# Cross-attention of four batches a core: the order of the last batch's instructions on TensorE, ScalarE and VectorE

## The chip, the cores and the metric

The kernel runs on all 8 cores of one Trainium2 chip, four batches of 32 on each core. The cores don't exchange data. The metric is the device time in microseconds of the slowest core.

## The reference

For each batch, `x` is 128 x 320 and `ctx_768` is 128 x 192; its last 4 rows (`ca`) are kept apart from the other 124 (`enc`).

```python
query = x @ Wq;  keyt = enc @ Wk;  valt = enc @ Wv
hs = mha(query, keyt, valt)                      # 8 heads of 40, over 124 keys
ca_q1 = einsum('btc,th->bch', ca, Wq_ca)[:, indices, :]
ca_hs1 = mha(ca_q1, x, x)                        # over 128 keys
ca_hs2 = mha(ca_hs1 @ Wq, ca @ Wk_ca, ca @ Wv_ca)  # over 4 keys
out = (hs + ca_hs2) @ Wout + b_out + x
```

## The kernel before

It is written by hand for five engines, each with its own list of instructions in program order; semaphores order the engines against each other. An engine works through its list strictly as it is written, and an instruction whose semaphore isn't there yet holds up all that stand behind it. A batch has three attentions. **A** is the first (`hs`), **B** the second (`ca_hs1`) and **C** the third (`ca_hs2`). Heads are taken in pairs; the even head of a pair lies in partition rows 0 to 63 and the odd one in rows 64 to 127, and a "half" `u` (0 or 1) is the four even or the four odd heads. Each half has its own bank of scores (`s_bank`) and of transposed scores (`t_bank`).

The steps of a batch `b`, with the engine and the tile that the profile shows:

- `scores_B` (TensorE, `s_bank`), `max_B` (VectorE, `maxB`), `high_maxima` and `low_maxima` (VectorE, `max_parts`), `transpose_maxima` (TensorE), `fill_queries` (VectorE, `c_full`), `shifted_scores_B` (TensorE L593, `t_bank`), `exp_B` (ScalarE, `pB`), `apply_probs_B` (TensorE L606, `b_bank`), `copy_out_B` (ScalarE, `outT`).
- `scores_A` (TensorE L636, `s_bank`), `max_A` and `shift_A` (VectorE, `maxA`, `shift`), `transpose_scores_A` (TensorE L645, `t_bank`), `exp_A` (ScalarE, `pA` and `p_hi`), `split_probs_A` (the low part `p_lo`, by GpSimd in the first three batches and by VectorE in the last), `apply_probs_A` (TensorE L661, `a_bank`, 20 products for each half), `sums_A` and `normalise_A` (VectorE, `recA`, `hs`).
- `scores_C` (TensorE L614, `b_bank`), `sums_C`, `weigh_shares_C`, `add_shares_C`, `max_C`, `shift_C` (VectorE, `recB`, `shares`, `s3`, `max3`, `sh3`), `exp_C` (ScalarE, `p3`), `add_probs_C`, `invert_sums_C`, `normalise_C` (VectorE, `sum3`, `rec3`, `p3n`), `transpose_probs_C` (TensorE L625), `copy_probs_C` (ScalarE, `p3T`), `low_probs_C` (VectorE, `p3T`).
- `transpose_hs` (TensorE L674), `round_hs` (ScalarE, `o_h`), `low_hs` (VectorE, `o_l` and `o_h`), `put_out_high` (TensorE L690 and L691, four products), `put_out_low` (L697 and L699, four products), `put_out_C` (L706, one product), `add_residual` (VectorE, `y`), then a DMA of `y` issued by SyncE.

The profile leaves numbers out of names, so `s3` reads `s`, `sh3` reads `sh`, `p3` reads `p`, `rec3` reads `rec` and `sum3` reads `sum` there. GpSimd splits the values (`v_res`, `v_lo`) and adds the bias to the residual (`xb`, L439, `add_bias`).

The work of one batch runs over into the next: the end of attention A of batch `b - 1`, its attention C from `weigh_shares_C` on, and its output are done during batch `b`. For the last batch (`b = 3`) there is nothing behind it, so its list, written apart from the loop, mixes the rest of batch 2 with batch 3 and ends with both outputs. The three lists that the change touches are those for the last batch in the blocks of TensorE, ScalarE and VectorE. The helpers are the same before and after. Waits that matter here: `transpose_probs_C` waits for `p3n`; `apply_probs_A(b, u)` for `p_lo` of that half; `sums_C` for `scores_C`; `round_hs` for `transpose_hs`; `low_hs` for `round_hs`; `put_out_low` for `low_hs`.

Of the kernel before, what the change touches and what calls it, by code (L numbers as in the profile page):

```python
# [301 lines left out]
def xattn_kernel(nc, x, xT, cT, c_rows, caT, wq, wk, wv, wkca, wvca, wqT, wout, bias, const, out, vw_parts):  # L302
# [3 lines left out]
    with ctx:  # L306
# [160 lines left out]
        def _(pe):  # L467
# [129 lines left out]
            def apply_probs_B(b):  # L597

                pe.wait_ge(s.expB_made, 2 * (b + 1))
                pe.wait_ge(s.x_loaded[b], 16)  # L600
                pe.wait_ge(s.c_filled, b + 1)
                if b == 0:
                    pe.wait_ge(s.g_placed, 3)
                for ch in range(PAIRS):
                    for u in range(2):
                        last = mm(m.b_bank[slot_rows(u), ch * S:(ch + 1) * S], m.x[:, b, 2 * ch + u, :],  # L606
                                  m.pB[:, u, ch, :], start=True, stop=True)
                last.then_inc(s.pvB_made, 1)

            def scores_C(b):  # L610

                pe.wait_ge(s.outT_copied, b + 1)
                for ch in range(PAIRS):
                    last = mm(m.b_bank[:, ch * 2 * SUMS:(ch + 1) * 2 * SUMS], m.outT[:, ch * S:(ch + 1) * S],  # L614
                              m.g[:, b, ch, :, :].rearrange("p j n -> p (j n)"), start=True, stop=True)
                last.then_inc(s.shares_made, 1)

            def transpose_probs_C(b):
                pe.wait_ge(s.p3n_made, b + 1)
                if b < B - 2:  # L620
                    pe.wait_ge(s.hs_made, b + 1)
                else:
                    pe.wait_ge(s.shifted, 2 * B - 1)
                    pe.wait_ge(s.p3T_split, b)
                nc.tensor.transpose(p3T_bank[b][0:NP3, 384:512], m.p3n[:, :], m.ident[:, :]).then_inc(s.p3T_made, 1)  # L625

            def scores_A(b, slots):

                pe.wait_ge(s.qT_copied, b + 1)
                pe.wait_ge(s.k_copied, 2 * (b // 2) + 2)  # L630
                at = (b % 2) * S
                for ch in range(PAIRS):
                    for u in slots:
                        if ch == 0:
                            pe.wait_ge(s.maxB_made, 2 * b + u + 1)
                        last = mm(m.s_bank[u][:, ch * SE:(ch + 1) * SE], m.qT[slot_rows(u), b % 2, ch, :],  # L636
                                  m.kT[slot_rows(u), b // 2, ch, at:at + SE], start=True, stop=True)
                        if ch == PAIRS - 1:
                            last.then_inc(s.sA_made, 1)

            def transpose_scores_A(b, u):
                pe.wait_ge(s.shifted, 2 * b + u + 1)
                pe.wait_ge(s.expB_made, 2 * b + u + 1)
                for ch in range(PAIRS):
                    last = nc.tensor.transpose(m.t_bank[u][0:SE, ch * S:(ch + 1) * S], m.shift[:, u, ch, :],  # L645
                                               m.ident[:, :])
                last.then_inc(s.tA_made, 1)

            def apply_probs_A(b, u):
                pe.wait_ge(s.p_split, 2 * b + u + 1)  # L650
                if u == 0:
                    pe.wait_ge(s.v_split, b + 1)
                    wait(pe, s.hs_made, b)
                    wait(pe, s.p3T_split, min(b, B - 2))
                    if b == 0:
                        pe.wait_ge(s.vw_split, 1)
                pairs = ((m.p_hi, m.v_hi), (m.p_hi, m.v_mid), (m.p_hi, m.v_lo), (m.p_lo, m.v_hi), (m.p_lo, m.v_mid))
                for ch in range(PAIRS):
                    h = 2 * ch + u
                    for n, (p, val) in enumerate(pairs):  # L660
                        last = mm(m.a_bank[:, h * (D + 1):(h + 1) * (D + 1)], p[0:SE, u, ch, :],  # L661
                                  val[0:SE, b % 2, h, :], start=(n == 0), stop=(n == len(pairs) - 1))
                last.then_inc(s.pvA_made, 1)

            def transpose_hs(b):
                pe.wait_ge(s.hs_made, b + 1)
                if b < B - 1:
                    wait(pe, s.y_added, b)
                    pe.wait_ge(s.k_copied, min(b + 3, 4))
                else:  # L670
                    pe.wait_ge(s.v_copied, B)
                bank = hsT_bank[b]
                for k in range(NX):
                    last = nc.tensor.transpose(bank[:, k * S:(k + 1) * S], whole_chunk(m.hs[:, :], k), m.ident[:, :])  # L674
                last.then_inc(s.oT_made, 1)
# [89 lines left out]
            scores_B(b)  # L765
            project_values(b)
            apply_probs_A(b - 1, 0)
            scores_A(b, [0])
            transpose_maxima(b)
            apply_probs_A(b - 1, 1)  # L770
            shifted_scores_B(b)
            scores_A(b, [1])
            transpose_scores_A(b, 0)
            apply_probs_B(b)
            transpose_scores_A(b, 1)
            transpose_hs(b - 1)
            transpose_probs_C(b - 1)
            scores_C(b)
            apply_probs_A(b, 0)
            apply_probs_A(b, 1)  # L780
            put_out_high(b - 1)
            transpose_hs(b)
            put_out_low(b - 1)
            put_out_C(b - 1)
            transpose_probs_C(b)
            put_out_high(b)
            put_out_low(b)
# [3 lines left out]
        def _(act):  # L791
# [168 lines left out]
            exp_B(b, 1)  # L960
            exp_C(b - 1)
            exp_A(b, 0)
            copy_out_B(b)
            exp_A(b, 1)
            copy_probs_C(b - 1)
            round_hs(b - 1)
            exp_C(b)
            round_hs(b)
            copy_probs_C(b)
# [2 lines left out]
        def _(dve):  # L972
# [101 lines left out]
            def max_A(b, u):  # L1074
                find_max(scores_of_A(u), m.maxA[:, u, :], s.sA_made, s.maxA_made, 2 * b + u + 1)
# [182 lines left out]
            b = B - 1  # L1258
            max_B(b, 1)
            high_maxima(b)  # L1260
            weigh_shares_C(b - 1)
            low_maxima(b)
            add_shares_C(b - 1)
            fill_queries(b)
            max_A(b, 0)
            max_C(b - 1)
            shift_A(b, 0)
            shift_C(b - 1)
            max_A(b, 1)
            sums_A(b - 1)  # L1270
            shift_A(b, 1)
            add_probs_C(b - 1)
            normalise_A(b - 1)
            invert_sums_C(b - 1)
            normalise_C(b - 1)
            split_probs_A(b, 0)
            split_probs_A(b, 1)
            sums_C(b)
            weigh_shares_C(b)
            add_shares_C(b)  # L1280
            sums_A(b)
            max_C(b)
            normalise_A(b)
            shift_C(b)
            low_hs(b - 1)
            add_probs_C(b)
            low_probs_C(b - 1)
            invert_sums_C(b)
            normalise_C(b)
            low_hs(b)  # L1290
            low_probs_C(b)
            add_residual(b - 1)
            add_residual(b)


# [80 lines left out]
```

## Time and profile before

| what | value |
|---|---|
| time, median of 3 runs | 74.49 us (74.48 to 74.76) |
| the profiled execution's own time | 74.45 us |
| its span on the slowest core (core 1) | 72.6 us |
| spans of the eight cores | 71.3 to 72.6 us |
| busy, TensorE products | 64.2 us (88% of the span), 620 |
| busy, VectorE | 50.8 us (70%), 142 instructions |
| busy, ScalarE | 41.2 us (57%), 97 |
| busy, GpSimd | 26.9 us (37%), 47 |

The span is from the first to the last instruction of a core; the time lies 1.85 us above it. All rows below are of core 1. A row of the time order gives the start, how long the instructions took together, the engine, the line, the operation and the tiles. TensorE's rows overlap, as products are pipelined, so the distance between two starts tells what one cost. An fp32 product is two passes, and counts x2.

### The profile page before, as it was taken

To read this page: it belongs to the slowest core of one execution; us is meant where nothing else is said; L and a number is where in the kernel's file an instruction comes from. 1 tells how busy PE (TensorE), PEld (TensorE's weight loads), DVE (VectorE), ACT (ScalarE), POOL (GpSimd) and SP (SyncE) were. 2 spreads that over 40 slices of the span, in tenths; PEclk is the share of its full clock that TensorE was granted. 3 is DMA by queue.
4 is the path that set the end of the run, shared out by engine and by line. 5 is a ranking of instruction groups with operands and counts; after the bars stand their busy time and mean duration, and the time that the engine had idled before them with its cause. 6 is when DMAs were issued, how large, how long until landed. Compare 5 with 4: busy or idle time off the path is not lost.

```text
span 72.6 us, 1731 instructions; the slowest of 8 cores (71.3 to 72.6 us)
## 1 busy us (share of the span) xinstructions
PE 64.2 (88%) x620; PEld 53.6 (74%) x620; DVE 50.8 (70%) x142; ACT 41.2 (57%) x97; POOL 26.9 (37%) x47
## 2 busy tenths in 40 slices
PE   4978636999999999899999999999999998996940
PEld 1325216998899998798977998978997996893720
DVE  3063249375769998409999833999957899799950
ACT  5252448535093858997359973439990477823100
POOL 5995000000647210288490476354066466000000
PEclk9999999999999999999999999999999999999996
DMA  0968999999982000005162002000003000000023
GB/s 5 234 143 260 286 240 241 259 288 295 384 320 78 5 0 0 0 0 179 29 170 86 0 0 99 0 0 0 0 0 98 6 0 0 0 9 0 0 74 107
DMA packets 4608, 7.07 MB, mean 97 GB/s; under 512 B 840, under 2 KB 3016, under 8 KB 4600
## 3 DMA queue, kind: packets, MB, share of 16 engines
q1 hardware_dynamic: 4600, 6.96, 33.4%
q8 instruction: 5, 0.08, 0.5%
q14 instruction: 3, 0.02, 0.2%
HBM read 5.98 MB, written 0.98 MB: 96 GB/s over the span
## 4 chain that ended last, share of the span: by engine, by line
PE 55%; DVE 21%; DMA 10%; issue 4%; SPq 3%; ACT 2%; DVEq 0%
DMA wk<-in_wk 10%; PE s_bank L636 6%; PE r L473 5%; PE t_bank L645 4%; PE r L537 4%; DVE maxA L1047 4%; PE a_bank L661 4%; PE b_bank L614 3%; PE r L474 3%; PE b_bank L606 3%; DVE shift L1080 3%; PE a_bank L548 2%; PE s_bank L575 2%; SPq L340 2%; PE r L476 2%
## 5 line engine op out<-in xcount | busy, mean ns | idle before, releaser
L445 POOL TENSOR_TENSOR p_lo<-pA,p_hi 124x512 f16<-124x512 f32 x6 | 7.0, 1165 | 11.6 <-ACT p_hi L856 10.6
L1047 DVE TENSOR_REDUCE maxB<-s_bank 128x4 f32<-128x512 f32 x8 | 5.3, 679 | 2.2 <-PE s_bank L575 2.1
L419 POOL TENSOR_TENSOR x_l<-xT,x_h 128x256 fp32r<-128x256 f32 x3 | 2.2, 732 | 11.8 <-ACT x_h L793 11.6
L1047 DVE TENSOR_REDUCE maxA<-s_bank 128x4 f32<-128x496 f32 x8 | 5.3, 664 | 1.0 <-PE s_bank L636 1.0
L636 PE MATMUL s_bank<-kT,qT 64*128 64x124 f32 x64 | 5.7, 284 | 0.0
L848 ACT ACTIVATE pB<-t_bank 128x512 f32<-128x512 f32 x8 | 4.3, 592 | 2.0 <-PE t_bank L593 2.0
L1080 DVE TENSOR_TENSOR shift<-s_bank,maxA 128x496 f32<-128x496 f32 x8 | 5.4, 670 | 0.0
L645 PE MATMUL t_bank<-ident,shift 128*124 128x128 f32 x32 | 4.9, 276 | 0.3 <-DVE shift L1080 0.3
L636 PEld LDWEIGHTS s_bank<-kT,qT 64*128 64x128 f32 x64 | 4.8, 187 | 0.3 <-issue 0.2
L1025 DVE SCALAR_TENSOR_TENSOR m_st<-r,const 128x512 bf16<-128x512 f32 x4 | 3.0, 751 | 2.9 <-PE r L537 2.8
L853 ACT ACTIVATE pA<-t_bank 124x512 f32<-124x512 f32 x8 | 4.7, 592 | 0.3 <-PE t_bank L645 0.3
L856 ACT ACTIVATE p_hi<-t_bank 124x512 f16<-124x512 f32 x8 | 4.8, 597 | 0.0
L432 POOL TENSOR_TENSOR v_lo<-v_res,v_mid 124x320 bf16<-124x320 f32 x4 | 3.1, 772 | 3.9 <-ACT v_mid L793 3.9
L711 PE MATMUL s_bank<-warm 128*128 128x512 bf16 x8 | 3.6, 631 | 1.0 <-DVE warm L974 1.0
L429 POOL TENSOR_TENSOR v_res<-v_nat,v_hi 124x320 f32<-124x320 f32 x4 | 3.1, 769 | 3.7 <-ACT v_nat L793 3.6
L661 PE MATMUL a_bank<-v_hi,p_hi 124*128 124x41 bf16 x32 | 4.4, 182 | 0.0
L606 PE MATMUL b_bank<-pB,x 128*64 128x128 f32 x64 | 4.4, 278 | 0.0
L661 PE MATMUL a_bank<-v_mid,p_lo 124*128 124x41 bf16 x32 | 4.4, 181 | 0.0
L661 PE MATMUL a_bank<-v_hi,p_lo 124*128 124x41 bf16 x32 | 4.4, 180 | 0.0
L661 PE MATMUL a_bank<-v_lo,p_hi 124*128 124x41 bf16 x32 | 4.4, 180 | 0.0
L661 PE MATMUL a_bank<-v_mid,p_hi 124*128 124x41 bf16 x32 | 4.4, 180 | 0.0
L645 PEld LDWEIGHTS t_bank<-ident,shift 128*124 128x124 f32 x32 | 3.6, 139 | 0.6 <-DVE shift L1080 0.5
(192 smaller groups left out, 214.7 us busy)
## 6 DMA issues: line engine op xcount, KB each, us to landing
x<-in_x SPq DMA_DIRECT2D x4, 256.0 KB, 9.6
xT<-in_xT SPq DMA_DIRECT2D x4, 192.0 KB, 8.3
out<-y SPq DMA_DIRECT2D x4, 160.0 KB, 1.9
wq<-in_wq SPq DMA_DIRECT2D x3, 176.0 KB, 4.3
cT<-in_cT SPq DMA_DIRECT2D x2, 256.0 KB, 7.8
wqT<-in_wqT SPq DMA_DIRECT2D x1, 512.0 KB, 7.2
wout<-in_wout SPq DMA_DIRECT2D x1, 480.0 KB, 9.4
vw<-vw_parts SPq DMA_DIRECT2D x3, 160.0 KB, 3.1
```

Source lines behind the costliest of these rows:

```text
L445: g.tensor_tensor(m.p_lo[0:SE, u, :, :], m.pA[0:SE, u, :, :], m.p_hi[0:SE, u, :, :], ALU.subtract).then_inc(s.p_split, 1)
L473: mm(dst, act_h(k), w_h[:, k, :], start=(k == 0), stop=False)
L606: last = mm(m.b_bank[slot_rows(u), ch * S:(ch + 1) * S], m.x[:, b, 2 * ch + u, :], m.pB[:, u, ch, :], start=True, stop=True)
L636: last = mm(m.s_bank[u][:, ch * SE:(ch + 1) * SE], m.qT[slot_rows(u), b % 2, ch, :], m.kT[slot_rows(u), b // 2, ch, at:at + SE], start=Tru ...
L645: last = nc.tensor.transpose(m.t_bank[u][0:SE, ch * S:(ch + 1) * S], m.shift[:, u, ch, :], m.ident[:, :])
L661: last = mm(m.a_bank[:, h * (D + 1):(h + 1) * (D + 1)], p[0:SE, u, ch, :], val[0:SE, b % 2, h, :], start=(n == 0), stop=(n == len(pairs) - 1))
L711: mm(m.s_bank[0][:, :], m.warm[:, :], m.warm[:, 0:1].to_broadcast([128, 512]), start=True, stop=True)
L848: nc.scalar.activation(m.pB[:, u, :, :], blocks(m.t_bank[u], S, PAIRS), ACT.Exp).then_inc(s.expB_made, 1)
L853: nc.scalar.activation(m.pA[0:SE, u, :, :], blocks(m.t_bank[u], SE, PAIRS), ACT.Exp).then_inc(s.expA_made, 1)
L856: nc.scalar.activation(m.p_hi[0:SE, u, :, :], blocks(m.t_bank[u], SE, PAIRS), ACT.Exp).then_inc(s.p_hi_made, 1)
L1047: v.tensor_reduce(dst, scores, AX.X, ALU.max).then_inc(sem, 1)
L1080: v.tensor_tensor(m.shift[:, u, :, :], scores_of_A(u), over(m.maxA[:, u, :], SE), ALU.subtract).then_inc(s.shifted, 1)
```

## The change

Only the order for the last batch changes, in three lists. On TensorE, the scores of attention A are made for both halves in one call; the transpose of `hs` of batch 2, the transpose of its probabilities of C and the first four products of its output come earlier; `scores_C` of batch 3 stands behind the first half of `apply_probs_A` and no longer ahead of it; the rest of batch 2's output stands ahead of `transpose_hs(3)`. On ScalarE `round_hs(2)` moves ahead of `copy_out_B(3)`. VectorE's list is ordered anew.

```diff
@@ TensorE, b = 3
-            scores_A(b, [0])
+            scores_A(b, range(2))
             transpose_maxima(b)
             apply_probs_A(b - 1, 1)
             shifted_scores_B(b)
-            scores_A(b, [1])
             transpose_scores_A(b, 0)
+            transpose_hs(b - 1)
             apply_probs_B(b)
             transpose_scores_A(b, 1)
-            transpose_hs(b - 1)
             transpose_probs_C(b - 1)
+            put_out_high(b - 1)
+            apply_probs_A(b, 0)
             scores_C(b)
-            apply_probs_A(b, 0)
             apply_probs_A(b, 1)
-            put_out_high(b - 1)
-            transpose_hs(b)
             put_out_low(b - 1)
             put_out_C(b - 1)
+            transpose_hs(b)
@@ ScalarE, b = 3
             exp_A(b, 0)
+            round_hs(b - 1)
             copy_out_B(b)
             exp_A(b, 1)
             copy_probs_C(b - 1)
-            round_hs(b - 1)
@@ VectorE, b = 3
             high_maxima(b)
+            low_maxima(b)
             weigh_shares_C(b - 1)
-            low_maxima(b)
             add_shares_C(b - 1)
+            max_A(b, 0)
             fill_queries(b)
-            max_A(b, 0)
+            shift_A(b, 0)
+            sums_A(b - 1)
             max_C(b - 1)
-            shift_A(b, 0)
+            normalise_A(b - 1)
             shift_C(b - 1)
             max_A(b, 1)
-            sums_A(b - 1)
             shift_A(b, 1)
             add_probs_C(b - 1)
-            normalise_A(b - 1)
+            low_hs(b - 1)
             invert_sums_C(b - 1)
             normalise_C(b - 1)
             split_probs_A(b, 0)
-            split_probs_A(b, 1)
             sums_C(b)
             weigh_shares_C(b)
+            split_probs_A(b, 1)
+            low_probs_C(b - 1)
             add_shares_C(b)
             sums_A(b)
             max_C(b)
             normalise_A(b)
             shift_C(b)
-            low_hs(b - 1)
+            add_residual(b - 1)
             add_probs_C(b)
-            low_probs_C(b - 1)
             invert_sums_C(b)
             normalise_C(b)
             low_hs(b)
             low_probs_C(b)
-            add_residual(b - 1)
             add_residual(b)
```

TensorE before, from the transpose of the second half of A on (`t_bank1`), with what each row waits for; L661 goes on for 40 products in two halves:

```order
L645 MATMUL t_bank1<-ident,shift 124x128 x3
L674 MATMUL r1<-ident,hs 128x128 [waits k_copied,y_added,hs_made]
L674 MATMUL r1<-ident,hs 128x128 x2
L625 MATMUL s_bank0<-ident,p3n 96x128 [waits p3T_split,shifted,p3n_made]
L614 MATMUL b_bank<-g,outT 128x66 [waits outT_copied]
L614 MATMUL b_bank<-g,outT 128x66 x3
L661 MATMUL a_bank<-v_hi,p_hi 128x41 [waits hs_made,p3T_split,v_split,p_split]
...
L661 MATMUL a_bank<-v_hi,p_hi 128x41 [waits p_split]
...
L690 MATMUL s_bank1<-wout_h,o_h 128x320 [waits shifted,o_rounded]
```

TensorE after the change, from the same place:

```order
L645 MATMUL t_bank1<-ident,shift 124x128 x3
L625 MATMUL s_bank0<-ident,p3n 96x128 [waits p3T_split,shifted,p3n_made]
L690 MATMUL s_bank1<-wout_h,o_h 128x320 [waits shifted,o_rounded]
L691 MATMUL s_bank1<-wout_l,o_h 128x320
L690 MATMUL s_bank1<-wout_h,o_h 128x320
L691 MATMUL s_bank1<-wout_l,o_h 128x320
L661 MATMUL a_bank<-v_hi,p_hi 128x41 [waits hs_made,p3T_split,v_split,p_split]
...
L614 MATMUL b_bank<-g,outT 128x66 [waits outT_copied]
L614 MATMUL b_bank<-g,outT 128x66 x3
L661 MATMUL a_bank<-v_hi,p_hi 128x41 [waits p_split]
```

`scores_C(3)` (L614) stood second behind the transposes and ahead of all L661; now it stands behind L625, four products of the output and the first 20 of L661.

VectorE before, from `shift_A(3, 1)` on to `sums_A(3)`:

```order
L1080 TENSOR_TENSOR shift<-s_bank,maxA 128x496 [waits tA_made,maxA_made]
L1138 TENSOR_REDUCE sum<-p 128x8 [waits p3_made]
L1098 TENSOR_TENSOR hs<-a_bank,recA 128x320 [waits oT_made,recA_made]
L1142 RECIPROCAL rec<-sum 128x8 [waits sum3_made]
L1148 TENSOR_TENSOR p3n<-p,rec 128x96 [waits p3T_made,rec3_made]
L1086 TENSOR_TENSOR p_lo<-pA,p_hi 124x512 [waits pvA_made,p_hi_made] x2
L1115 RECIPROCAL recB<-b_bank 128x8 [waits shares_made]
L1119 TENSOR_TENSOR shares<-b_bank,recB 128x256 [waits recB_made]
L1124 TENSOR_REDUCE s<-shares 128x32 [waits weighted]
L1093 RECIPROCAL recA<-a_bank 128x8 [waits pvA_made]
```

VectorE after the change, from `low_hs(2)` on; between the same `shift_A(3, 1)` and the first of these rows stands `sum3` alone:

```order
L1104 TENSOR_TENSOR o_l<-r,o_h 128x256 [waits o_rounded]
L1106 TENSOR_TENSOR o_h<-r,o_h 64x128
L1141 RECIPROCAL rec<-sum 128x8 [waits sum3_made]
L1147 TENSOR_TENSOR p3n<-p,rec 128x96 [waits p3T_made,rec3_made]
L1085 TENSOR_TENSOR p_lo<-pA,p_hi 124x512 [waits pvA_made,p_hi_made]
L1114 RECIPROCAL recB<-b_bank 128x8 [waits shares_made]
L1118 TENSOR_TENSOR shares<-b_bank,recB 128x256 [waits recB_made]
L1085 TENSOR_TENSOR p_lo<-pA,p_hi 124x512 [waits pvA_made,p_hi_made]
L1154 TENSOR_TENSOR p3T<-s_bank,p3T 32x128 [waits p3T_copied]
L1123 TENSOR_REDUCE s<-shares 128x32 [waits weighted]
L1092 RECIPROCAL recA<-a_bank 128x8 [waits pvA_made]
```

`low_hs(2)` now stands ahead of `p3n` of batch 2, and the two `p_lo` have `recB` and `shares` of batch 3 between them, which wait for `scores_C(3)`. Line numbers of ScalarE's and VectorE's blocks are one lower after the change.

## Rows read from the trace of the kernel before

**Rows 1.** The chain that ended last, core 1: start, us, what

```profile
61.73 0.67 PE t_bank L645 x4
...
63.53 0.69 DVE p_lo L1086
...
69.79 0.49 DVE y L1161
```

**Rows 2.** Time order, TensorE, L636 of batch 2 and of batch 3

```profile
46.60 1.16 PE L636 MATMUL s_bank<-kT,qT 64*128 64x124 f32 x16
...
56.76 1.15 PE L636 MATMUL s_bank<-kT,qT 64*128 64x124 f32 x8
```

**Rows 3.** Time order, VectorE, first half of the last batch

```profile
56.74 0.17 DVE L1059 CAST max_parts<-maxB 128x8 bf16<-128x8 f32 x1
56.82 0.41 DVE L1119 TENSOR_TENSOR shares<-b_bank,recB 128x256 f32<-128x256 f32 x1
...
57.27 0.60 DVE L1124 TENSOR_REDUCE s<-shares 128x32 f32<-128x256 f32 x1
...
58.11 0.29 DVE L1069 TENSOR_TENSOR c_full<-b_bank,c_st 128x128 bf16<-128x128 f32 x1 [0.23 <-PE b_bank L582]
...
59.61 0.77 DVE L1133 TENSOR_TENSOR sh<-s,max 128x32 f32<-128x32 f32 x1
60.30 0.66 DVE L1047 TENSOR_REDUCE maxA<-s_bank 128x4 f32<-128x496 f32 x1
```

**Rows 4.** Time order, GpSimd, the two additions of the bias

```profile
59.46 1.68 POOL L439 TENSOR_TENSOR xb<-x,bias 128x320 f32<-128x320 f32 x2
```

**Rows 5.** Time order, TensorE, the last batch

```profile
58.51 0.41 PE L593 MATMUL t_bank<-c_full,m_st 64*128 64x128 bf16 x8
...
62.77 1.00 PE L614 MATMUL b_bank<-g,outT 128*128 128x66 f32 x8
...
66.15 0.55 PE L674 MATMUL r<-ident,hs 128*128 128x128 f32 x3 [0.51 <-DVE hs L1098]
...
67.97 0.31 PE L625 MATMUL s_bank<-ident,p3n 128*96 128x128 f32 x1
...
68.74 0.42 PE L697 MATMUL r<-wout_h,o_h 128*128 128x320 f32 x1
```

**Rows 6.** Time order, ScalarE, the last batch

```profile
58.94 1.08 ACT L848 ACTIVATE pB<-t_bank 128x512 f32<-128x512 f32 x2 [0.41 <-PE t_bank L593]
...
62.41 0.60 ACT L853 ACTIVATE pA<-t_bank 124x512 f32<-124x512 f32 x1 [0.30 <-PE t_bank L645]
...
66.73 0.49 ACT L793 ACTIVATE o_h<-r 128x384 fp32r<-128x384 f32 x1 [0.28 <-PE r L674]
```

**Rows 7.** Time order, VectorE, second half of the last batch

```profile
62.30 0.26 DVE L1148 TENSOR_TENSOR p3n<-p,rec 128x96 f32<-128x96 f32 x1
...
65.37 0.20 DVE L1093 RECIPROCAL recA<-a_bank 128x8 f32<-128x8 f32 x1
...
65.60 0.49 DVE L1098 TENSOR_TENSOR hs<-a_bank,recA 128x320 f32<-128x320 f32 x1
...
66.11 0.42 DVE L1105 TENSOR_TENSOR o_l<-r,o_h 128x256 fp32r<-128x256 f32 x1
66.56 0.29 DVE L1107 TENSOR_TENSOR o_h<-r,o_h 64x128 fp32r<-64x128 f32 x1
```

**Rows 8.** Stretches of time, only L661: stretch, length, busy, granted clock, DMA

```profile
63.60:64.80 1.20, 1.18 (x40) 1.09 (x40) 1.00 0.05 14
57.90:58.60 0.70, 0.67 (x20) 0.57 (x20) 1.00 0.01 2
```

**Rows 9.** Stretches, core 1: busy of PE, PEld, DVE, ACT, POOL; clock, DMA

```profile
9.80:11.40 1.60, 0.00 (x0) 0.00 (x0) 0.99 (x5) 0.97 (x3) 0.00 (x0) 1.00 1.03 227
...
71.00:71.50 0.50, 0.00 (x0) 0.00 (x0) 0.00 (x0) 0.00 (x0) 0.00 (x0) 0.70 0.72 259
```

## The prediction

> **What bounds the kernel now.** Nothing ahead of the last batch changes, so only what happens after about 56.7 us of the span counts. The chain of waits comes first: it shows that the end hangs on the last half of attention A. Its transpose runs at 61.73, `p_lo` of that half at 63.53, and the last `y` starts at 69.79 and takes 0.49 [rows 1]. From `p_lo` to the last `y` is 6.26 us, in which the chain lies on VectorE first and on TensorE last. I then read each engine's time order for its distances. Two habits of VectorE give almost all of them: an instruction that doesn't need the one ahead starts about 0.08 before that one ends (`shares` at 56.82 behind the cast of 56.74 + 0.17), and one that does need it starts 0.02 to 0.04 after the end (`s3` at 57.27 behind `shares`, 56.82 + 0.41) [rows 3]. Every time below is an estimate from such distances.
>
> **The scores of A in one call.** In batch 2 both halves together, 16 passes, took 1.16 us; in batch 3 one half alone, 8 passes, took 1.15 [rows 2]. The halves lie in different partition rows and run side by side, so the second call, about 1.1 us of TensorE, is saved. What does it buy? `maxA` of the first half can start as soon as VectorE is free. With `low_maxima` (some 0.15) ahead, `shares` starts at 57.00, `s3` at 57.45 and ends at 58.05, and `maxA` starts at 57.97 and ends at 58.63. But `c_full` now stands behind it: 58.55 instead of 58.11 [rows 3], end 58.84. `shifted_scores_B` waits for that: L593 at 58.90 instead of 58.51. `pB` comes 0.43 after it and an activation of this size takes 0.60 [rows 5, 6], so the first half of B's exponentials ends at 59.93, and the transpose of A's first half, which shares `t_bank0` with it, starts at 59.97. The products saved go into this wait. The exponential of A starts 0.68 after its transpose (61.73 to 62.41, [rows 1, 6]): `pA` 60.65, `p_hi` 61.13 (the second of two activations starts 0.48 behind the first, as 1.08 for two shows [rows 6]).
>
> **The second half of A doesn't move.** `sh3` took 0.77 us at 59.61, and `maxA` came only at 60.30 [rows 3]. GpSimd's first addition of the bias lies from 59.46 to about 60.30 (two in 1.68) [rows 4]; `sh3`, which works in SBUF alone, ended with it. After the change `normalise_A(2)` stands ahead and `sh3` is ready at about 60.0, still inside that addition. So it waits to the same 60.3, `maxA` of the second half again starts at 60.30, and its transpose again at 61.73. TensorE is then just free: `transpose_hs(2)`, at about 60.46, and `apply_probs_B` fill the time between the two transposes of A.
>
> The Trainium skill (SBUF — State Buffer, Who interferes with whom) says that a VectorE instruction with two SBUF inputs contends with a GpSimd instruction that reads SBUF, and that the later one blocks for the whole instruction. By it the wait persists to the end of the addition that is running, as the row has it; were it left out, `maxA` would come 0.2 us sooner, and the sum would be the same, as this half isn't on the new path. By that rule, the trace agrees: 0.77 us in place of a short one.
>
> **The new path.** ScalarE's `round_hs(2)` follows `p_hi`: 61.61 to 62.10 (0.49, [rows 6]). VectorE has nothing but `sum3` to do from 61.67 on and waits for it, since `low_hs(2)` now stands ahead of `p3n`. Then, by [rows 7]: `o_l` 62.13, `o_h` 0.45 later at 62.58, end 62.87; `rec3` 62.90; `p3n` 0.23 later at 63.13 (as `recA` to `hs`), end 63.39, where it was 62.56. TensorE: L625 at 63.45; the four products of the output and the change over take 0.77 (67.97 to 68.74, [rows 5]), so L661 starts at 64.22. Its `p_lo` starts behind `p3n` at 63.31 and, by the 0.69 of its like [rows 1], is ready at 64.00, just ahead. 20 products of L661 take 0.67 alone and 40 take 1.20, 0.53 for the first 20 [rows 8], so `scores_C(3)` starts at 64.75. It was 62.77. It takes 1.00 [rows 5]: `recB` of batch 3 at 65.78, `shares` at 66.01.
>
> Here the order bites. The second `p_lo` needs only `p_hi`, ready at about 63.6, but it stands behind `recB` and `shares`, which wait for `scores_C(3)`. It starts at 66.34 (before: 63.53 [rows 1]). VectorE has waited some 1.8 us (64.00 to 65.78) with its one urgent piece of work in hand. Behind `p_lo`: end 67.03; L661 67.09; 0.67 of products [rows 8], `recA` at 67.80 (VectorE is busy with `low_probs_C(2)` and `s3` until then, so they hide); `hs` 68.03 to 68.52; L674 68.58; `o_h` on ScalarE 0.58 later (66.15 to 66.73, [rows 5, 6]), 69.16 to 69.65; `low_hs(3)` 69.68 to 70.42; L697 70.48; last `y` 1.05 later (68.74 to 69.79 [rows 1, 5]): 71.53.
>
> A second way to the same point goes by the output of batch 2: L697 of batch 2 behind the second half of L661 at 67.62, `y(2)` at 68.67, `sum3` 69.08, `rec3` 69.29, `p3n` 69.52 to 69.78, L625 69.84, plus 0.77 is L697 of batch 3 at 70.61. That is a little later and decides: the last `y` starts at **71.66**, 1.87 us after the 69.79 of before. What the new order gives back is seen in the tail, 5.3 us from `p_lo` to `y` instead of 6.26, since C's work no longer stands between. It costs 2.8 at `p_lo` and returns 0.94.
>
> The store of `y(3)` lies behind it as before. The profiled execution's own 74.45 us plus 1.87 is 76.3; the median shown, 74.49, differs by 0.04. A measurement of this kernel tells about 0.5% (0.37 us) from no change.
>
> **Bounds.** Below: if no wait on TensorE behind the transpose of 61.73 existed, its four products would leave at about 62.22, and L625 with the output (0.77), L661 (0.53) and `scores_C` (1.03) would give `recB` at 64.55, `p_lo` at 65.11, and with the same tail `y` at 70.43: +0.64, 75.1 us. So even then it isn't faster. Above: each of the 15 or so hand-overs may be 0.03 off, +0.4; 76.7. The chain below `p_lo` has no unknown operation in it.
>
> **Rivals.**
> 1. *Faster: VectorE never waits long for `scores_C(3)`.* Then the saved TensorE work and the clean tail pay: `p_lo` at 63.53 with a tail of 5.3 gives `y` at 68.85, 73.5 us. It decides at L614: to keep `y` at 69.79 the second `p_lo` must start by 64.5 and L614 by 62.9. For it speaks that L614 started at 62.77 before; against it, that the four products, L625 and 20 of L661 now stand in front. Chance 0.04; no change, 0.04.
> 2. *The bias addition wins the port.* GpSimd's second addition follows the first without a gap [rows 4]; if at 60.3 it goes ahead of `sh3`, that ends at about 61.25 instead of 60.38, `exp_C(2)` holds `pA` on ScalarE behind it until about 61.45, and the path starts 0.8 later: 77.1. Before the change `sh3` had waited and won [rows 3]; it again arrives ahead of the second addition. Chance 0.07. The Trainium skill (the same section) has it that issue order decides who blocks, which speaks for `sh3`.
> 3. *TensorE's clock falls.* TensorE gets idle stretches of about 1 us (62.3 to 63.4) and 1.4 us (65.7 to 67.1). The clock of core 1 stayed at 1.00, 2.4 GHz, through 1.6 us without a product at 9.80, and fell to 0.70 in the half microsecond from 71.0, its products having ended by 69.8 [rows 9]. If it fell to 1.2 GHz at about 67, the products still on the path (0.67, about 0.5 of L674, 1.82 for the output) would take up to 3 us more, partly hidden: 78 to 79. Chance 0.06.
> 4. *The mechanism holds, but smaller.* Less waiting before `p3n` or quicker hand-overs: 75.1 to 75.7. Chance 0.11.
>
> **The numbers.** The forecast, 75.7 to 76.9, has 0.68; with the four above it makes 1.0. The range from 75.4 to 77.2 leaves out most of the clock's case, the faster and unchanged ones and a part of the fourth. Slower by over 0.5% holds for all but rival 1 and no change: 0.92.
>
> **What the new profile would show.** L636 x16 at 56.76 in 1.16 us; `c_full` at about 58.55; `maxA` of the second half still at 60.3 behind a long `sh3`; VectorE idle for about 1.8 us ahead of `recB`, released by L614, and the second `p_lo` right behind `shares` at 66.3; L614 at about 64.7; the tail from `p_lo` to `y` 5.3 us. I am wrong if L614 starts before 63.5, if `p_lo` isn't held by `recB`, or if the granted clock falls behind 62 us.

## The result and the profile after

The changed kernel takes 78.12 us, the median of 5 runs (77.68 to 78.52). Its ratio to the kernel before is 1.0482, with a 95% interval of 1.0406 to 1.0559: 3.0 to 4.2 us slower. The ratio is taken from the fast executions alone (77.68 and 78.44); the three others, in which the cores of one die took longer than those of the other, lie in the same range (77.74 to 78.52). The forecast was 76.3 us, its range 75.4 to 77.2. The sign was right and the time lies above the range. The profiled execution took 77.68 us, with a span of 75.9 on its slowest core.

Two parts make up the loss, and only a look at all eight cores separates them. First the cores of the profiled execution:

```profile
core 3: 75.9 us, clock 0.945
core 4: 74.5 us, clock 0.949
```

I measure the last batch on every core from the start of VectorE's cast of `max_parts` to the start of the last `y`. That takes the start-up out, which differs from core to core. Before the change this distance was 13.02 to 13.07 us on all eight cores (56.74 to 69.79 on core 1 [rows 1, 3]). After it, it is 15.23 to 15.25 on cores 1, 4, 5, 6 and 7, and 16.58, 16.70 and 16.82 on cores 2, 0 and 3.

Core 4 shows the new order by itself. Time order on VectorE, core 4, after: start, us, engine, line, operation, and in brackets the idle time ahead and what ended it.

```profile
56.53 0.17 DVE L1058 CAST max_parts<-maxB 128x8 bf16<-128x8 f32 x1
...
58.37 0.27 DVE L1068 TENSOR_TENSOR c_full<-b_bank,c_st 128x128 bf16<-128x128 f32 x1
...
59.78 0.36 DVE L1132 TENSOR_TENSOR sh<-s,max 128x32 f32<-128x32 f32 x1
60.07 0.66 DVE L1046 TENSOR_REDUCE maxA<-s_bank 128x4 f32<-128x496 f32 x1
...
62.04 0.42 DVE L1104 TENSOR_TENSOR o_l<-r,o_h 128x256 fp32r<-128x256 f32 x1 [0.51 <-ACT o_h L792]
...
63.06 0.26 DVE L1147 TENSOR_TENSOR p3n<-p,rec 128x96 f32<-128x96 f32 x1
63.23 0.68 DVE L1085 TENSOR_TENSOR p_lo<-pA,p_hi 124x512 f16<-124x512 f32 x1
65.78 0.21 DVE L1114 RECIPROCAL recB<-b_bank 128x8 f32<-128x8 f32 x1 [1.86 <-PE b_bank L614]
...
66.36 0.68 DVE L1085 TENSOR_TENSOR p_lo<-pA,p_hi 124x512 f16<-124x512 f32 x1
...
68.03 0.21 DVE L1092 RECIPROCAL recA<-a_bank 128x8 f32<-128x8 f32 x1
...
71.77 0.49 DVE L1160 TENSOR_TENSOR y<-r,xb 128x320 f32<-128x320 f32 x1 [0.78 <-PE r L706]
```

The cast is 0.21 earlier than the 56.74 of [rows 3], so 0.21 is to be added for a comparison with the forecast. VectorE waits 1.86 us for L614, `scores_C(3)`, and the second `p_lo` follows `shares`, as forecast.

TensorE, core 4, after:

```profile
56.54 1.16 PE L636 MATMUL s_bank<-kT,qT 64*128 64x124 f32 x16
...
59.87 0.63 PE L645 MATMUL t_bank<-ident,shift 128*124 128x128 f32 x4 [0.76 <-ACT pB L847]
...
61.78 0.65 PE L645 MATMUL t_bank<-ident,shift 128*124 128x128 f32 x4
63.37 0.31 PE L625 MATMUL s_bank<-ident,p3n 128*96 128x128 f32 x1 [0.93 <-DVE p3n L1147]
...
64.66 1.09 PE L614 MATMUL b_bank<-g,outT 128*128 128x66 f32 x8
67.10 0.19 PE L661 MATMUL a_bank<-v_hi,p_hi 124*128 124x41 bf16 x1 [1.36 <-DVE p_lo L1085]
...
68.81 0.55 PE L674 MATMUL r<-ident,hs 128*128 128x128 f32 x3 [0.20 <-DVE hs L1097]
69.94 0.31 PE L625 MATMUL s_bank<-ident,p3n 128*96 128x128 f32 x1 [0.58 <-DVE p3n L1147]
```

L636 x16 takes 1.16 us for both halves, as in batch 2 [rows 2]. L614 starts at 64.66, which with the 0.21 is 64.87, 2.10 us after the 62.77 of [rows 5]. The two longest new idle stretches stand ahead of L625 (0.93) and of the second half of L661 (1.36).

Core 3, the slowest, does the same up to 67.4 us and then runs on with a slower TensorE. TensorE's last pieces on core 3, after, and VectorE's cast and last `y` on it:

```profile
64.44 1.09 PE L614 MATMUL b_bank<-g,outT 128*128 128x66 f32 x8
...
68.83 0.84 PE L674 MATMUL r<-ident,hs 128*128 128x128 f32 x3
70.24 0.45 PE L625 MATMUL s_bank<-ident,p3n 128*96 128x128 f32 x1 [0.57 <-DVE p3n L1147]
70.34 0.61 PE L690 MATMUL r<-wout_h,o_h 128*128 128x320 f32 x1
```

```profile
56.30 0.17 DVE L1058 CAST max_parts<-maxB 128x8 bf16<-128x8 f32 x1
...
73.12 0.49 DVE L1160 TENSOR_TENSOR y<-r,xb 128x320 f32<-128x320 f32 x1 [1.81 <-PE r L706]
```

Stretches of core 3, then of core 4, after: stretch, length, busy time of PE, PEld, DVE, ACT, POOL, then the granted clock and DMA.

```profile
62.00:63.00 1.00, 0.22 (x2) 0.00 (x0) 0.90 (x4) 1.00 (x3) 0.00 (x0) 1.00 0.00 0
65.00:66.00 1.00, 0.53 (x5) 0.39 (x4) 0.40 (x2) 0.00 (x0) 0.00 (x0) 1.00 0.00 0
66.00:67.00 1.00, 0.12 (x5) 0.12 (x6) 0.97 (x3) 0.00 (x0) 0.00 (x0) 1.00 0.00 0
67.00:68.00 1.00, 1.00 (x22) 1.00 (x21) 0.94 (x4) 0.00 (x0) 0.00 (x0) 0.74 0.00 0
70.00:73.00 3.00, 2.76 (x10) 2.45 (x10) 1.19 (x4) 0.48 (x2) 0.00 (x0) 0.50 0.15 55
```

```profile
66.00:67.00 1.00, 0.00 (x0) 0.00 (x0) 0.98 (x2) 0.00 (x0) 0.00 (x0) 1.00 0.00 0
70.00:71.50 1.50, 1.50 (x10) 1.34 (x10) 0.92 (x3) 0.27 (x1) 0.00 (x0) 1.00 0.31 109
```

On core 3 the clock goes from 1.00 (2.4 GHz) to 0.50 (1.2 GHz) within the stretch from 67 to 68, behind the nearly idle 66 to 67 (0.12 us busy). L674 x3 takes 0.84 in place of 0.55. Core 4 idles as much, and its clock stays at 1.00. Core 3's `y` of batch 3 starts at 73.12 behind a cast at 56.30: 16.82 us. So the order costs 15.24 - 13.05 = **2.19 us**, read on the five cores with a steady clock; the other three have the same lists. The clock costs another **1.34 to 1.58 us on three of the eight**, the three slowest.

### The profile page after: what moved, and what is told of

Read it like the earlier page. It is cut to its first block, busy times and chain, and to the rows that moved or that the text cites. A ratio compares the mean times of both kernels' runs of the same rounds, so it can differ in the third digit from the quotient of the medians.

```text
span 75.8 us, 1730 instructions; the slowest of 8 cores (73.3 to 75.9 us)
## 1 busy us (share of the span) xinstructions
PE 65.1 (86%) x620; PEld 54.3 (72%) x620; DVE 50.7 (67%) x142; ACT 41.2 (54%) x97; POOL 26.9 (36%) x47
## 4 chain that ended last, share of the span: by engine, by line
PE 57%; DVE 19%; DMA 8%; issue 5%; ACT 4%; SPq 2%; DVEq 0%
DMA cT<-in_cT 8%; PE b_bank L614 5%; PE s_bank L636 4%; PE a_bank L661 4%; PE r L473 4%; PE t_bank L645 4%; PE r L537 3%; PE b_bank L606 3%; PE r L474 2%; PE a_bank L548 2%; DVE maxA L1046 2%; PE s_bank L575 2%; SPq L340 2%; DVE wout_l L1186 2%; PE t_bank L526 2%
## 5 line engine op out<-in xcount | busy, mean ns | idle before, releaser
L661 PE MATMUL a_bank<-v_hi,p_hi 124*128 124x41 bf16 x32 | 4.4, 183 | 1.4 <-DVE p_lo L1085 1.4
L891 ACT ACTIVATE p<-sh 128x32 f32<-128x32 f32 x4 | 0.9, 230 | 7.1 <-DVE sh L1132 7.1
L636 PE MATMUL s_bank<-kT,qT 64*128 64x124 f32 x64 | 4.6, 284 | 0.0
L661 PEld LDWEIGHTS a_bank<-v_hi,p_hi 124*128 124x128 f16 x32 | 3.1, 96 | 1.9 <-DVE p_lo L1085 1.5
L661 PE MATMUL a_bank<-v_mid,p_lo 124*128 124x41 bf16 x32 | 4.4, 181 | 0.0
L661 PE MATMUL a_bank<-v_hi,p_lo 124*128 124x41 bf16 x32 | 4.4, 180 | 0.0
L661 PE MATMUL a_bank<-v_lo,p_hi 124*128 124x41 bf16 x32 | 4.4, 180 | 0.0
```

## The experiments

Each kernel is compared with the kernel before, run on the same chip; the chip is not the same for all experiments. The distance from the cast to the last `y` is given beside the time; it is that of the profiled execution and tells 0.05 us apart, where the intervals of the time are 0.2 to 0.8 us to either side. The lists edited are those of batch 3. e1, e2, e3, e5, e6, e10 and e11 edit the changed kernel, e4, e7, e8 and e9 the kernel before.

**e1: the second `p_lo` ahead of C's sums**

```diff
             split_probs_A(b, 0)
+            split_probs_A(b, 1)
             sums_C(b)
             weigh_shares_C(b)
-            split_probs_A(b, 1)
```

> The changed kernel with one line of VectorE's list moved: the second p_lo of the last batch stands ahead of recB and shares of batch 3 and no longer behind them. Theory (the wait for scores C is the cost, and the idle stretch it puts on TensorE lets the clock fall): p_lo starts right behind the first one, about 2.4 us earlier, the second 20 products of L661 follow scores C without a gap, recA comes some 0.8 us earlier (VectorE's s3 and the products now set it), the idle stretch of TensorE from 65.7 is gone, and the clock stays at 1.00 on most cores: 75.4 to 76.0 us. Rival one (the clock falls whatever TensorE's gaps are, once the tail is this late): 76.8 to 77.5, with a granted clock of 0.5 from about 67 us. Rival two (the wait was covered by something else): p_lo moves and the end doesn't, 78.

Measured: 76.43 us, ratio 1.0246 [1.0150, 1.0342]. The distance is 14.62 on the five cores whose clock stayed, and 14.99 to 15.31 on three whose clock fell at about 70 us. On core 2, whose clock stayed, both `p_lo` are done early and `recB` waits all the same:

```profile
63.05 1.28 DVE L1085 TENSOR_TENSOR p_lo<-pA,p_hi 124x512 f16<-124x512 f32 x2
65.59 0.21 DVE L1114 RECIPROCAL recB<-b_bank 128x8 f32<-128x8 f32 x1 [1.26 <-PE b_bank L614]
...
67.23 0.21 DVE L1092 RECIPROCAL recA<-a_bank 128x8 f32<-128x8 f32 x1
```

VectorE's wait with urgent work in hand was real, but taking it away gives back only 0.62 of the 2.19, and the time missed the 75.4 to 76.0 expected. The second half of L661 can't use the early `p_lo` at once, since on TensorE it stands behind `scores_C(3)` whatever VectorE does: it starts at 65.39. Its products (0.67 [rows 8]) are through at about 66.1, yet `recA` starts only at 67.23: on VectorE it stands behind `recB`, `shares` and `s3`, which all wait for `scores_C(3)` too.

**e2: `scores_C(3)` right behind A's transposes**

```diff
             transpose_scores_A(b, 1)
+            scores_C(b)
             transpose_probs_C(b - 1)
             put_out_high(b - 1)
             apply_probs_A(b, 0)
-            scores_C(b)
```

> The changed kernel with one line of TensorE's list moved: scores C of the last batch (L614) stands right behind the transpose of A's second half, ahead of L625, the four output products and the first half of L661. VectorE's list is that of the change. Theory: L614 starts at about 62.7 (when outT is copied), recB and shares follow the first p_lo at 64.0 without a wait, the second p_lo starts at about 64.5 in place of 66.4, TensorE has no idle stretch over 1 us, the clock stays, and the time is 74.3 to 75.0 us, the kernel before within 0.5. Rival (other parts of the new list cost as much): 75.5 or more. Rival on the clock: falls on some core, 76 or more.

Measured: 74.96 us, ratio 1.0016 [0.9965, 1.0067]. One line moved takes the whole loss back, as far as the time can tell. The distance is 13.40 to 13.41 on all eight cores, and no clock falls before the last `y`. TensorE, then VectorE, core 4 of this run:

```profile
63.10 1.11 PE L614 MATMUL b_bank<-g,outT 128*128 128x66 f32 x8
64.04 0.27 PE L625 MATMUL s_bank<-ident,p3n 128*96 128x128 f32 x1
```

```profile
57.08 0.17 DVE L1058 CAST max_parts<-maxB 128x8 bf16<-128x8 f32 x1
...
64.50 0.21 DVE L1114 RECIPROCAL recB<-b_bank 128x8 f32<-128x8 f32 x1
64.74 0.43 DVE L1118 TENSOR_TENSOR shares<-b_bank,recB 128x256 f32<-128x256 f32 x1
65.08 0.68 DVE L1085 TENSOR_TENSOR p_lo<-pA,p_hi 124x512 f16<-124x512 f32 x1
...
70.48 0.49 DVE L1160 TENSOR_TENSOR y<-r,xb 128x320 f32<-128x320 f32 x1 [0.78 <-PE r L706]
```

L614 fills the wait for `p3n`, and `recB` no longer waits at all, though VectorE's list is that of the change. Of the order's 2.19 this one position is worth 1.84; 0.35 is left for all the rest.

**e6: `scores_C(3)` only ahead of L661**

```diff
             put_out_high(b - 1)
-            apply_probs_A(b, 0)
             scores_C(b)
+            apply_probs_A(b, 0)
```

> The changed kernel with scores C (L614) one place earlier, ahead of the first half of L661 and still behind L625 and the output products: half a dose. Theory: L614 starts 0.5 us earlier (about 64.2), recB and the second p_lo 0.5 earlier, TensorE's idle stretch behind scores C is shorter by that and by the products that now lie in it: between the changed kernel and the one with scores C early, 75.7 to 76.6; 75.9 where no core's clock falls. Rival (only L625's wait for p3n counts): no better than 77.5.

Measured: 76.50 us, ratio 1.0209 [1.0154, 1.0265]; distance 14.62 to 14.66 on all cores, no clock falls before the last `y`, and the time is within the 75.7 to 76.6 expected. Passing the 20 products of L661, the forecast's 0.53, gives 0.60. The other 1.24 of e2 lies in passing L625, which waits for `p3n`, and the four products behind it.

**e11: `low_hs(2)` behind the first `p_lo`**

```diff
-            low_hs(b - 1)
             invert_sums_C(b - 1)
             normalise_C(b - 1)
             split_probs_A(b, 0)
+            low_hs(b - 1)
```

> The changed kernel with low_hs of batch 2 behind the first p_lo on VectorE and no longer ahead of rec3 and p3n. TensorE's list stays, scores C behind the first half of L661. Theory (of scores C's lateness, the larger part is VectorE's wait for o_h ahead of p3n, which L625 and all behind it wait for): p3n at 62.1 in place of 63.1, L625 at 62.4, L614 at 63.9 (set by the first p_lo, now at about 62.3), the second p_lo at 65.5, from cast to last y 14.2 to 14.5 us, TensorE's idle stretch ahead of L625 gone. Rival (TensorE's order alone decides): above 15.0.

Measured: 76.51 us, ratio 1.0281 [1.0236, 1.0327]. On core 3, whose clock stayed, the distance is 14.09, 0.1 below the 14.2 to 14.5 expected: it gives back 1.15 of the 2.19. `p3n` no longer waits for `round_hs(2)`, and L625, L661 and L614 all come earlier. e2 and e11 shorten the same stretch (1.84 and 1.15 are more than 2.19 together), so they don't add. On the other seven cores the clock fell between 65 and 68 us and the distance is 15.1 to 15.5. The ratio improves from 1.0482 to 1.0281, about 1.5 us, which agrees with 1.15 given the width of the two intervals; what is left of the loss is still order (1.04) and clock. TensorE's wait ahead of L625 is gone, that ahead of the second half of L661 stays, on core 3:

```profile
65.98 0.19 PE L661 MATMUL a_bank<-v_hi,p_hi 124*128 124x41 bf16 x1 [1.36 <-DVE p_lo L1085]
```

**e10: `c_full` ahead of `maxA`**

```diff
-            max_A(b, 0)
             fill_queries(b)
+            max_A(b, 0)
```

> The changed kernel with c_full again ahead of the maximum of A's first half on VectorE. Theory (behind maxA it is late by 0.44 us, and B's exponentials and the transpose of A's first half with it): L593 at 58.5, that transpose 0.3 us earlier, and all of the path behind it, since scores C keeps its place: from the last batch's cast to the last y 14.9 us in place of 15.24. Rival (not on the path): 15.2. The clock may fall as in the changed kernel; the distance is read on cores where it doesn't.

Measured: 77.89 us, ratio 1.0468 [1.0416, 1.0520]; distance 15.07 on the two cores with a steady clock, between the two expectations. So the later `c_full` costs 0.17 us, half of what was expected. The clock fell on the other six cores, with distances of 15.71 to 16.83.

**e3: unread products in the two idle stretches**

`fill(n)` puts `n` products of a tile of zeros into TensorE's list; nothing reads their result.

```diff
             transpose_scores_A(b, 1)
+            fill(4)
             transpose_probs_C(b - 1)
...
             scores_C(b)
+            fill(5)
             apply_probs_A(b, 1)
```

> The changed kernel, all orders as they are, with products that nothing reads put into TensorE's idle stretches (onto a bank that is free then): 4 of 512 columns behind the transpose of A's second half, 5 behind scores C, 0.21 us each at full clock. They do no useful work. Theory (the 3.6 us are 1.9 of order and 1.7 of clock): the order's cost stays and the clock's goes: every core at a granted clock of 1.00 to the end, spans 73.3 to 74.5, time 76.2 to 76.8. Rival (the clock isn't tied to TensorE's idleness here): 77.7 or more. If the products themselves get in the way, L625 or the second L661 start later than in the changed kernel.

Measured: 77.23 us, ratio 1.0315 [1.0203, 1.0427], so 1.5 to 3.2 us above before. The median missed the 76.2 to 76.8 expected. The 2.19 of the order lies inside, where for the change itself the interval begins at 3.0. The distance is 15.23 to 15.25 on all eight cores. Stretches of core 4 of this run, as above:

```profile
66.00:67.00 1.00, 1.00 (x5) 0.27 (x3) 0.96 (x3) 0.00 (x0) 0.00 (x0) 1.00 0.00 0
67.00:68.00 1.00, 0.73 (x22) 0.73 (x22) 0.94 (x3) 0.00 (x0) 0.00 (x0) 1.00 0.00 0
70.00:73.00 3.00, 1.80 (x10) 1.41 (x10) 1.55 (x5) 0.34 (x2) 0.00 (x0) 1.00 0.15 55
```

Nothing of the order changed and the idle stretches were filled: in the profiled execution the clock stayed at 1.00 up to the last `y` on all eight cores.

**e5: the same, and six more unread products**

```diff
             apply_probs_A(b - 1, 1)
+            fill(1)
             shifted_scores_B(b)
+            fill(3)
...
             transpose_hs(b)
+            fill(2, m.a_bank)
             transpose_probs_C(b)
```

> As the filled kernel of before (4 and 5 products that nothing reads), with 6 more in the other idle stretches of TensorE in the last batch: 1 ahead of L593, 3 behind it, 2 behind the last transpose of hs. The orders of all useful work are those of the change. Theory (what the first filling left over the forecast is a clock that still fell on some core, in stretches that it hadn't filled): no core's clock falls before the last product, the spans lie at 73.0 to 74.6 in every execution and the time at 76.2 to 76.7 with little spread. Rival (the clock at the tail doesn't follow TensorE's idle stretches): some core falls again, 77.0 or more.

Measured: 77.30 us, ratio 1.0319 [1.0266, 1.0372], 2.0 to 2.8 us above before; distance 15.24 to 15.25 on all eight cores. The median missed the expectation (76.2 to 76.7) and lies where the rival had it, but no core's clock fell, as the rival needs, and the interval again holds 2.19. The kernel before took 74.82 on this chip, so 2.19 more is 77.0 here. In the profiled execution the slowest core's clock was still at 0.50 well into the start-up, and its cast came only at 57.54; the fillers can't reach that. Core 1 of this run, columns as above:

```profile
8.00:10.00 2.00, 1.21 (x2) 0.57 (x2) 0.81 (x2) 1.13 (x2) 0.00 (x0) 0.50 0.99 269
14.00:16.00 2.00, 2.00 (x12) 2.00 (x11) 0.67 (x2) 0.60 (x1) 0.00 (x0) 0.50 1.04 328
```

Against the change's 1.0482, e5 puts the clock's part of the time at 1.0482 - 1.0319, or about 1.2 us. The interval of e5 ends at 1.0372, below the 1.0406 where that of the change begins; that of e3 ends at 1.0427 and overlaps it.

**e4: both halves of A's scores in one call, in the kernel before**

```diff
-            scores_A(b, [0])
+            scores_A(b, range(2))
             transpose_maxima(b)
             apply_probs_A(b - 1, 1)
             shifted_scores_B(b)
-            scores_A(b, [1])
```

> The kernel before with one part of the change alone: the scores of A of the last batch for both halves in one call. Theory (maxA of the second half is held by sh3, which waits for GpSimd's addition, and not by its scores): L636 takes 1.16 us for 16 passes, 1.1 us of TensorE are saved, maxA stays at 60.3, and the time is that of before within 0.2 us: 74.3 to 74.7. Rival (TensorE was the bound there): 73.5 to 74.1, maxA of the second half at 59.7.

Measured: 74.71 us, ratio 1.0004 [0.9959, 1.0049]; distance 13.01 to 13.04. TensorE saves 1.1 us of work and the end doesn't move. `maxA` of the second half is ready and stands behind a long `sh3`, on core 2:

```profile
60.03 0.76 DVE L1132 TENSOR_TENSOR sh<-s,max 128x32 f32<-128x32 f32 x1
60.72 0.66 DVE L1046 TENSOR_REDUCE maxA<-s_bank 128x4 f32<-128x496 f32 x1
```

**e7 and e8: `sh3` out of the way.** Both keep e4's call, move `shift_C(2)`, with `add_probs_C(2)` behind it, to the place behind the second half's maximum and shift and `normalise_A(2)`, and `exp_C(2)` behind the first `exp_A`. e7 also moves L625 behind L661's first half, the first `p_lo` forward and `round_hs(2)` ahead of `copy_probs_C(2)`. The edit of e8, on VectorE and ScalarE:

```diff
             shift_A(b, 0)
-            shift_C(b - 1)
             max_A(b, 1)
             sums_A(b - 1)
             shift_A(b, 1)
-            add_probs_C(b - 1)
             normalise_A(b - 1)
+            shift_C(b - 1)
+            add_probs_C(b - 1)
...
-            exp_C(b - 1)
             exp_A(b, 0)
+            exp_C(b - 1)
```

> The kernel before with both halves of A's scores in one call, the maximum and shift of the second half ahead of sh3 and normalise_A of batch 2, exp C of batch 2 behind the first exp A, scores C ahead of L625, and the first p_lo ahead of C's sums. Theory (the saved TensorE time can be used once the second half of A doesn't stand behind sh3, which waits for GpSimd): maxA of the second half at about 59.6 in place of 60.3, its transpose at about 61.1 in place of 61.7, the second p_lo at 63.2 in place of 63.5 (ScalarE holds it), VectorE without an idle stretch, last y 0.6 to 0.8 earlier: 73.6 to 74.0 us. Rival (VectorE's work from 60 us on is the bound and the stretch that sh3 stalled comes back elsewhere): 74.2 to 74.6.

> As the one above, but TensorE's list is that of before (with both halves in one call) and VectorE's C sums stay ahead of the first p_lo: only sh3 and normalise_A of batch 2 move behind the second half of A, with exp C of batch 2 behind the first exp A. Theory: maxA of the second half at 59.6, its transpose at 61.1, a gain of 0.3 to 0.6 us: 73.9 to 74.2. Rival (no gain): 74.3 to 74.7.

Measured: e7 74.66 us, ratio 0.9970 [0.9940, 1.0001], distance 12.74 to 12.76; e8 74.47 us, ratio 0.9969 [0.9937, 1.0001], distance 12.73 to 12.77. Both gain 0.3 us in the distance: less than half of what e7 was expected to give and the low end of e8's 0.3 to 0.6. Both times miss their expectations, and the gain is at the edge of what the time can tell. On core 2 of e8, `maxA` follows at once and `sh3` runs freely:

```profile
59.93 0.67 DVE L1046 TENSOR_REDUCE maxA<-s_bank 128x4 f32<-128x496 f32 x1
...
61.62 0.18 DVE L1132 TENSOR_TENSOR sh<-s,max 128x32 f32<-128x32 f32 x1
```

From the cast, `maxA` is now at 2.87 us in place of 3.56 ([rows 3]: 56.74 to 60.30), 0.69 sooner. Only 0.3 of it arrives. TensorE, the same core:

```profile
60.65 1.09 PE L606 MATMUL b_bank<-pB,x 128*64 128x128 f32 x16
61.68 0.65 PE L645 MATMUL t_bank<-ident,shift 128*124 128x128 f32 x4
```

The second half's shift is done at 61.30, but its transpose stands behind `apply_probs_B` and starts at 61.68, which is 4.62 behind the cast where it was 4.99 [rows 1, 3]. The wait has only gone over to TensorE. e7's further moves add nothing to e8's.

**e9: e8 with half of the last output ahead of the last L625**

```diff
             put_out_C(b - 1)
+            put_out_high(b, [0])
             transpose_probs_C(b)
-            put_out_high(b)
+            put_out_high(b, [1])
```

> The kernel with sh3 later (both halves in one call, the second half of A ahead of sh3) and one change at the very end: two of the four high products of the last output stand ahead of the last transpose of C's probabilities, which waits for p3n. Theory (the last stretch is set by p3n, L625, four products and the rest one behind the other): the two products fit into TensorE's wait ahead of L625, the last y starts up to 0.3 us earlier, until VectorE's y of batch 2 holds it: from the last batch's cast to the last y 12.4 to 12.5 us in place of 12.75, time 0.5 to 0.8 below before. Rival (they delay L625 and the low part of p3T, which then holds the last product): no gain, 12.7 or more.

Measured: 74.26 us, ratio 0.9949 [0.9912, 0.9987]; distance 12.74 to 12.76, the same as e8's, so the new step did nothing for the path and the rival holds. This is the one version whose interval lies below 1, 0.1 to 0.7 us faster than before; with a distance equal to e8's, it isn't shown to be faster than e8, whose interval ends at 1.0001.

## Why the prediction missed

Each step of the forecast beside core 4 with 0.21 added:

- **Both halves in one call**: right. 1.16 us for x16, and nothing from it on the path (e4).
- **`c_full` late**: right, 58.55 forecast and 58.58 measured. Price 0.17 (e10).
- **The second half of A doesn't move**: right for its maximum, 60.30 forecast and 60.28 measured, and for the reason given. `sh3` started at 59.99, where the forecast had 60.0, and was held to the end of the addition. On core 4's own time it ran from 59.78 to 60.14; GpSimd's additions there:

```profile
59.24 1.68 POOL L439 TENSOR_TENSOR xb<-x,bias 128x320 f32<-128x320 f32 x2
```

The first of the two, half of 1.68, ends at about 60.08, 0.06 before `sh3`. Before the change it ended at about 60.30 and `sh3` at 60.38 [rows 3, 4]. In e8 `sh3` starts at 61.62, when both additions (1.69 us from 59.77) are over, and takes 0.18. The Trainium skill (SBUF — State Buffer, Who interferes with whom) has the later of two such instructions blocked until the other is through. By that rule, the trace agrees: 0.77, 0.36 and 0.18 go with how much of the first addition was still to come. The transpose of that half was forecast at 61.73 and came at 61.99, since TensorE was still busy with `apply_probs_B`; `p_lo` of that half waited much longer for `recB`, so this 0.26 isn't on the path.
- **The wait for `round_hs(2)`**: `o_l` at 62.13 forecast and 62.25 measured, `p3n` 63.13 and 63.27, L614 64.75 and 64.87. The hand-overs up to `o_l` were together 0.12 longer than read off; up to L614 nothing was added.
- **The wait for `scores_C(3)`**: 65.78 forecast and 65.99 measured. L614 took 1.09, not the 1.00 of [rows 5].
- **The second `p_lo`, "here the order bites"**: 66.34 forecast, 66.57 measured. The place is right but the cause half right: e1 shows that VectorE's order is worth 0.62 and e2 that TensorE's is worth 1.84. The end hangs on `scores_C(3)` in two ways, through `p_lo` and through `s3` ahead of `recA`, and moving `p_lo` leaves the other.
- **The tail**: the last `y` at 71.66 forecast, 71.98 measured, by the way of batch 2's output that I had found the later one. `recA` started after `s3` (67.39 + 0.60), at 68.24 where I had 67.80; `hs` behind it pushed `y(2)` from 68.67 to 68.98, which adds 0.1 to the 0.2 of the steps above.

The order term of the sum was therefore mis-sized: 1.87 forecast, 2.19 measured. From the wait for `round_hs(2)` on, every step of the path came later than forecast, by 0.12 at first and 0.32 at the end. That alone would be 74.45 + 2.19 = 76.6, inside the range.

**The step that failed is the clock.** The sum had no term for it: the forecast let TensorE's clock stay at 2.4 GHz through the new idle stretches and gave rival 3, its fall, 0.06. On three of eight cores it fell to 1.2 GHz, at about 67 as the rival has it, and cost 1.34 to 1.58 us there and about 1.2 us in the time. That 78.12 lies inside the rival's 78 to 79 is in part luck: it had 1.7 to 2.7 us on top of 76.3 for the clock, and only with the order's larger term does the measured fall come to 78. The evidence for the low chance was that core 1's clock stayed through an idle stretch at 9.80 [rows 9]. But core 1 is the core of the page, and not like most of the others. Core 2 of the same execution, before the change:

```profile
6.00:8.00 2.00, 0.99 (x3) 0.48 (x3) 0.53 (x1) 0.81 (x2) 0.39 (x2) 0.98 0.99 264
8.00:10.00 2.00, 1.21 (x2) 0.57 (x2) 1.25 (x3) 1.00 (x3) 0.00 (x0) 0.50 0.94 280
10.00:12.00 2.00, 1.04 (x5) 1.07 (x6) 1.77 (x9) 1.70 (x6) 0.00 (x0) 0.50 1.02 268
```

Core 2's clock is at 0.50 from 8 to 12 us, and those of cores 3 to 7 are at 0.50 from 10 to 12 as well; cores 0 and 1 alone kept 1.00. The trace of before thus had six falls on eight cores in a start-up in which TensorE idles much of the time (0.99 of 2 us busy from 6 to 8 on core 2), and I had read one of the two exceptions. The start-up is not the tail, but with eight cores and the time set by the slowest, a fall that takes each core with some chance is likely to show. A look at all cores would have spoken for far more than 0.06, and for a term for the clock in the sum.

That the idle stretches cause it is shown as far as these runs go. In the profiled executions the clock fell before the last `y` on 3 of 8 cores after the change, 3 in e1, 6 in e10 and 7 in e11, and on none of 16 when the stretches were filled (e3, e5) and nothing else was changed. Nor did it in e6, where the two stretches are 0.93 and 0.85 us, and in e2, where none is over 0.8. What stays open is why at equal idling one core falls and another doesn't, and why e11, which has lost one of the two stretches (L625 no longer waits) and kept the other (1.36 us), fell on more cores than the change.

## What to carry to other kernels

Before a move on one engine's list, ask of the step pushed back (here `scores_C`) who waits for it on the other engine, and what stands behind both; a step whose input is ready early and whose result another engine waits for belongs ahead of a step that has to wait itself. A work saving on an engine that isn't waited for is worth nothing until the wait next to it is also gone (1.1 us of TensorE gave 0 in e4, and 0.3 in e8 together with the move of `sh3`). And where a change opens idle stretches on TensorE, look at the granted clock of all cores, not of the profiled one alone: the slowest of eight sets the time.

## What the runs showed of the hardware

- A fall of TensorE's clock from 2.4 to 1.2 GHz at 67 to 68 us cost 1.34 to 1.58 us on a core whose last `y` starts at about 73. From L674 to the last `y` core 3 took 4.29 us (68.83 to 73.12) where core 4 took 2.96 (68.81 to 71.77). It took some cores and not others at equal work.
- Nine unread products of 128x512 in two idle stretches kept the clock on every core of the profiled execution and didn't make the end later (15.24 with and without).
- Distances inside one batch agree to 0.05 us between eight cores when the clock is steady, while 16 of the 17 times of the kernel before, beside e9 to e11, lie between 74.00 and 74.94. A distance tells effects of 0.2 us that the time can't.
- `sh3`, 128x32 elements in SBUF, took 0.77, 0.36 or 0.18 us, by how much of GpSimd's addition was left when it came.
